# A mixture-of-experts block: the order of the loads on SyncE and one wait of TensorE changed

## The edit

SyncE loads the quarters of tile n + 4 in step n (tiles 2 and 3 ahead of the loop) where it loaded those of tile n + 2. The wait for a free buffer is the same one, that tile n + 2 (before: n) has been turned. The down weights are loaded in the step two behind the first tile of an expert's split and the gate and up weights one behind, each a step later than before. At its end SyncE waits for the quarters loaded past the last tile. On TensorE the gate of tile n waits for the silu of tile n - 1 in place of its product; the transposes behind the gate keep their own wait for that product.

```diff
+AHEAD = 4
...
                     load_slot_quarters(1, 1)
                     for n in range(0, SLOT_COLS, TAB_TILES):
                         load_slot_tab(n)
+            for n in range(2, AHEAD):
+                load_slot_quarters(n, n % 2)
             load_unit(walked(sp, NEXT_AT, SLOT_TILES + 1), 1)
...
             def expert_step(n, b):
 
-                load_slot_quarters(n + 2, b)
+                load_slot_quarters(n + AHEAD, b)
+                if not isinstance(n, int):
+                    with sp.If(walked(sp, LOAD_AT, n - 2) > 0):
+                        load_unit(walked(sp, NEXT_AT, n - 2), walked(sp, UNIT_AT, n - 2) + 2, DN_CHUNKS)
                 if not isinstance(n, int) or n > 0:
                     with sp.If(walked(sp, LOAD_AT, n - 1) > 0):
-                        load_unit(walked(sp, NEXT_AT, n - 1), walked(sp, UNIT_AT, n - 1) + 2, DN_CHUNKS)
-                with sp.If(walked(sp, LOAD_AT, n) > 0):
-                    load_unit(walked(sp, NEXT_AT, n), walked(sp, UNIT_AT, n) + 2, GU_CHUNKS)
-
-            expert_steps(sp, expert_step)
+                        load_unit(walked(sp, NEXT_AT, n - 1), walked(sp, UNIT_AT, n - 1) + 2, GU_CHUNKS)
+
+            tiles = expert_steps(sp, expert_step)
+            for b in range(2):
+                sp.wait_ge(equarters_in[b], (tiles // 2 + AHEAD // 2) * (KC * 16))
+                alone(sp)
...
                 pe.wait_ge(ehtlo_done, n + 1)
-                at_least(pe, eprod_done, n)
+                at_least(pe, esilu_done, n)
                 pe.wait_ge(lo_done, chunks)
                 up_or_gate(n, b, now, I, ps_g, egate_done)
```

## The program it belongs to

```python
def _L0_ffn_ref(hidden_states, gate_w, expert_gate_up, expert_down, ...):
    E, K, I, SI = (16, 4, 352, 1408)
    x = hidden_states.reshape(-1, H)                       # (2048, 512)
    routing_probs = softmax(x @ gate_w.T)
    topk_w, topk_idx = top_k(routing_probs, K)
    combine = (one_hot(topk_idx, E) * (topk_w / topk_w.sum(...))[..., None]).sum(1)
    shared = _silu_mul(x @ shared_gate_up.T, SI) @ shared_down.T
    shared = shared * sigmoid(x @ shared_gate_vec.T)
    def step(acc, ew):
        w_gu, w_d, cw = ew
        h = _silu_mul(x @ w_gu.T, I)
        return (acc + h @ w_d.T * cw[:, None], None)
    sparse, _ = scan(step, zeros, (expert_gate_up, expert_down, combine.T))
    return shared + sparse
```

## Where the time went without the edit

| what | us |
|---|---|
| measured, median of 3 | 1003.28 |
| the profiled execution: its own time | 999.5 |
| its span in the profile | 997.8 |
| TensorE busy in the span | 882.9 |
| VectorE busy | 536.7 |
| ScalarE busy | 396.7 |
| start of the first and of the last product of the expert stage | 404.2 and 983.0 |
| TensorE busy in 900 to 950 us, granted clock 1.00 | 47.00 |
| TensorE busy in 850 to 900 us, granted clock 0.90 | 38.41 |

### Profiler output for the unedited kernel

One profiled execution on the slowest core, in us unless ns is written; L12 is line 12 of the kernel. 1 busy time (PEld: TensorE's weight loads), 2 busy tenths in 40 slices (PEclk: granted clock), 3 DMA queues, 4 the chain that ended last, 5 costly groups with the idle time before them and its releaser, 6 DMA issues.

```text
span 997.8 us, 20641 instructions
## 1 busy us (share of the span) xinstructions
PE 882.9 (88%) x4308; PEld 762.1 (76%) x4309; DVE 536.7 (54%) x1004; ACT 396.7 (40%) x699; POOL 233.0 (23%) x248
## 2 busy tenths in 40 slices
PE   6999999999999999788797788797787798779995
PEld 4888888888888888677786777687776687678884
DVE  7888886589744554444443444444443444453542
ACT  3656744342433442342442442342442443343331
POOL 0110000007774000022231222222222222222232
PEclk9999999999999999898898898999999998899998
DMA  6879699839889480555545554655654654654443
GB/s 244 327 279 307 244 316 313 315 115 359 311 303 312 143 190 34 148 121 102 140 92 132 139 120 87 146 121 106 140 114 106 136 125 95 146 121 105 83 81 46
DMA packets 113768, 171.21 MB, mean 172 GB/s; under 512 B 22784, under 2 KB 66816, under 8 KB 113728
## 3 DMA queue, kind: packets, MB, share of 16 engines
q1 hardware_dynamic: 92144, 109.86, 37.2%
q0 software_dynamic: 21296, 60.37, 24.7%
q10 hardware_dynamic: 288, 0.52, 0.2%
HBM read 101.96 MB, written 68.75 MB: 171 GB/s over the span
## 4 chain that ended last, share of the span: by engine, by line
PE 57%; DMA 10%; issue 10%; SPq 7%; DVE 7%; DVEq 4%; ACTq 3%; ACT 2%; POOL 0%; POOLq 0%
PE ps_gu L1252 10%; PE ps_gu L1253 10%; PE ps_gu L1254 10%; DMA quarters<-sorted_rows 10%; PE ps_sy L1252 6%; PE ps_sy L1254 6%; PE ps_sy L1253 6%; SPq L403 4%; DVE weights L889 3%; DVEq L284 3%; PE ps_tr L1252 2%; SPq L374 2%; PE ps_tr L1254 2%; PE ps_tr L1253 2%; ACTq L284 2%
## 5 line engine op out<-in xcount | busy, mean ns | idle before, releaser
L1510 POOL DMA_INDIRECT out_rows<-y_ring,scatter_row x72 | 116.7, 1621 | 449.8 <-issue 372.1
L1252 PE MATMUL ps_tr<-weights,ht_hi 128*128 x288 | 108.0, 375 | 90.9 <-DVE act_buf L1195 90.7
L1189 DVE TENSOR_TENSOR at_lo<-ps_gu,at_hi 128x384 fp32r<-128x384 f32 x72 | 40.1, 557 | 230.1 <-ACT at_hi L655 230.0
L1252 PEld LDWEIGHTS ps_tr<-weights,ht_hi 128*128 128x128 f32 x288 | 61.6, 214 | 111.3 <-issue 109.6
L1252 PE MATMUL ps_gu<-sht,wsh 128*128 128x512 f32 (+1 forms) x360 | 139.9, 389 | 1.5 <-DVE sht L830 1.5
L1254 PE MATMUL ps_gu<-sht,wsh 128*128 128x512 f32 (+1 forms) x360 | 138.9, 386 | 0.0
L1253 PE MATMUL ps_gu<-sht,wsh 128*128 128x512 f32 (+1 forms) x360 | 138.9, 386 | 0.0
L1057 DVE STREAM_TRANSPOSE ht_rows<-quarters 128x512 f32<-128x512 f32 x74 | 80.3, 1087 | 93.2 <-DMA quarters<-sorted_rows 93.2
L669 ACT ACTIVATE y_ring<-ps_sy,slot_tab 128x512 f32<-128x512 f32 x72 | 49.5, 687 | 185.7 <-PE ps_sy L1254 185.7
L1253 PE MATMUL ps_tr<-weights,ht_hi 128*128 x288 | 102.2, 355 | 0.0
L1254 PE MATMUL ps_tr<-weights,ht_lo 128*128 x288 | 102.2, 355 | 0.0
(11 more groups left out here) (192 smaller groups left out, 1661.9 us busy)
## 6 DMA issues: line engine op xcount, KB each, us to landing
sh_stage<-in_sh SPq DMA_DIRECT2D x44, 768.0 KB, 5.7
sorted_rows<-empty_row POOLq DMA_DIRECT2D x21, 1088.0 KB, 7.7
stage<-in_gu SPq DMA_DIRECT2D x64, 352.0 KB, 4.2
quarters<-sorted_rows SPq DMA_DIRECT2D x296, 64.0 KB
stage<-in_dn SPq DMA_DIRECT2D x32, 256.0 KB, 4.5
h_rows<-hn_ring SPq DMA_DIRECT2D x16, 256.0 KB, 6.2
hn_ring<-h_rows SPq DMA_DIRECT2D x48, 64.0 KB, 4.7
out_rows<-acc_first SPq DMA_DIRECT2D x12, 256.0 KB, 2.9
```

The source lines that it names most:

```text
L1189: v.tensor_tensor(at_lo[:, :], ps_at[:, 0:len(DOWN) * P], at_hi[:, :], ALU.subtract).then_inc(eatlo_done, 1)
L1252: pe.matmul(dst, lhs_hi, rhs_hi, start=start, stop=False)
L1510: pool.indirect_dma_start(out, bass.IndirectOffsetOnAxis(ap=scatter_row[:, b:b + 1], axis=0), y_ring[:, b, :], None, bounds_check=TOKENS + ...
```

## Timing with the edit

Run time went down by 13.7%.

The kernel after takes 866.09 us (median of four runs, 865.48 to 867.15) against 1003.5 us before (1003.23 to 1003.78). The ratio is 0.8632, with a 95% interval of 0.8617 to 0.8647.

The account below looks back on a forecast made before the run. The prediction took late quarter loads to bound the expert stage: 71 steps, each 1.6 us shorter, give 114 us off 1003.3, so 889 us, range 872 to 918; faster 0.96, same 0.02, slower 0.02.

Parts of the forecast that it names:

- What bounds the stage, a late load that stops TensorE about twice for each expert: Expert stage: quarters stand behind weights waiting for VectorE's split; the next gate waits for the product, 83.0 us over 39 waits.
- Quarters issued about two steps, 12 us, before their turn: SyncE's queue: quarters leave once their buffer is free, in time since first issue to turn took 6.43 us.
- Weight loads a step later do no harm: SyncE's queue: weight loads start a step later, which experts of four to six tiles allow; no time given.
- The step of 6.5 to 6.6 us: Expert stage: each of 71 steps falls from 8.15 us to 6.5 to 6.6 us, 114 us off.
- the delay by VectorE's splits: Expert stage: splits still delay some steps, so a step takes 6.5 to 6.6 us, against 6.18 us undisturbed.
- the slack that the new wait gives: TensorE: the gate waits for a silu that ends early; the transpose behind it gains a gate's length of slack.
- Some may come back through the scatter-adds: Scatter-adds waited 77.7 us over 14 waits for earlier ones to land; denser loads share their engines.
- The price of this risk: Scatter-adds: at 1 us a tile lost, the kernel takes about 950 us; the range holds half of it.
- The clock, low for some microseconds after each stall: TensorE in the expert stage: after each stall the clock is low for some microseconds; no separate size given.

## Looking back

### Why the prediction was right in its mechanism and too small in its size

The measured outcome is 137.4 us less, and its main cause is the late load of a tile's quarters. SyncE issues in order, and before the change it reached the quarters of a tile only after the next expert's weight loads, which wait for VectorE's split of the tile before: its queue waited 147.4 us over 51 times for the splits, and not once after the change. One such split of the kernel before:

```profile
704.83 0.84 DVE L889 TENSOR_TENSOR weights<-stage,weights 128x704 f32 x1
```

The buffer for the next quarters was free at 698.18 us, the weight loads left at 705.90, behind this split, and the quarters at 709.34. With the loads' new order alone, and the gate's old wait, the kernel took 882.23 us: 120.2 us off. With the gate's new wait alone it took 975.92 us, 26.6 us off. The whole change took off 137.4 us, less than the 146.8 us of the two: the gate's wait is worth 26.6 us beside late quarters and about 16 us beside timely ones.

- **What bounds the stage, a late load that stops TensorE about twice for each expert: right, though the two stops are not alike.** VectorE waited for quarters 26 times before, 13 times 4.9 to 5.5 us (behind gate and up weights) and 13 times 0.7 to 1.8 us (behind down weights); TensorE's stalls behind them were 4.5 to 5.1 us and at most 1.5 us. After the change VectorE waits for no quarters and TensorE is busy for 348.91 of the 350 us from 450 to 800 us (370.33 of the 450 us from 450 to 900 us before).
- **Quarters issued about two steps, 12 us, before their turn: right in effect, the lead somewhat too long.** In the stretch read the quarters now stand 8.2 to 10.9 us between first issue and turn, against 6.43 us before, and no turn waits.
- **Weight loads a step later do no harm: right.** With them at their old steps the kernel took 867.15 us, and its stage 447.1 us against 447.3 us. They are no help there either. With the quarters back at two tiles ahead and the weights late it took 869.56 us; beside the gate's new wait, either half of the new order is enough.
- **The step of 6.5 to 6.6 us: wrong, and this is the step that failed.** The range's lower end was missed by 6 us. For the delay by VectorE's splits I took 0.3 to 0.4 us a step more than the 6.18 us read from an undisturbed stretch, with no row behind that term: in the trace of the kernel before, TensorE's waits at the splits come to 8.1 us over 14 times, 0.11 us a step. The chip gave 6.30 us; with nothing added the same sum gives 863 us. 71 times the 0.25 us between 6.55 and 6.30 is 18 of the 23 us between 889 and 866. Of the rest, 4 us are that the profiled execution of before ran that much shorter than the timed ones, and 1 us that the one of after ran longer than its median. The splits do delay the product, but TensorE doesn't see it, because of the other half of the change. The size shows in the kernel with the new loads and the gate's old wait: its step is 6.51 us, just what I had forecast for the whole. I had named the slack that the new wait gives and then priced the stage as if it weren't there.
- **Some may come back through the scatter-adds: it did not.** GpSimd waited 71.6 us over 17 waits for landings, longest 4.7 us, against 77.7 us, 14 and 6.2 us before, though the DMA engines' share rose from 0.56 (450 to 900 us) to 0.72 (450 to 800 us). ScalarE, which would pass such a wait on, waited for TensorE alone before it wrote a scaled tile. With the quarters two tiles ahead and the weights late GpSimd waited even 122.3 us over 28 times, and the stage still took 447.0 us. The price of this risk was also added up wrong: at 1 us a tile, 71 steps on top of 889 us give 960 us and not 950, so a range that ends at 918 holds less than half of it. Widening the range upward for this, and not downward, was part of the miss.
- **The clock, low for some microseconds after each stall: right in kind, and left without a number of its own.** It was inside the 8.15 us a step. Its part is about 30 us, worked out below.

How the slack works can be read from the kernel after, at a tile whose step holds a split of gate and up weights (VectorE, then TensorE):

```profile
655.26 0.87 DVE L896 TENSOR_TENSOR weights<-stage,weights 128x704 f32 x1
656.02 0.53 DVE L1202 TENSOR_TENSOR act_buf<-act_buf,ps_gu 128x352 f32<-128x352 f32 x1
656.46 2.50 DVE L896 TENSOR_TENSOR weights<-stage,weights 128x704 f32 x3
```

```profile
655.93 0.39 PE L1261 MATMUL ps_sy<-weights,at_lo 96*128 x1
656.17 0.32 PE L1259 MATMUL ps_tr<-weights,ht_hi 128*128 x1
...
658.08 0.49 PE L1397 MATMUL ps_gu<-ident,act_buf 128*128 128x128 f32 x3
```

The product runs to 656.02 + 0.53 = 656.55 us, a chunk of the split having gone first. The last down matmul starts at 655.93 and the next gate at 656.17, before the product has ended. With the old wait it would have had to stand until after 656.55 us. The transposes, which do need the product, follow at 658.08, 1.5 us after it.

The clock's part can be read too. In the kernel before, one matmul of the gate follows the other like this (columns: start us, duration us), first ahead of a stall and then behind it:

```profile
700.62 0.32 PE L1254 MATMUL ps_tr<-weights,ht_lo 128*128 x1
...
700.78 0.32 PE L1252 MATMUL ps_tr<-weights,ht_hi 128*128 x1
...
717.71 0.42 PE L1252 MATMUL ps_tr<-weights,ht_hi 128*128 x1 [4.50 <-DVE act_buf L1195]
...
718.14 0.33 PE L1254 MATMUL ps_tr<-weights,ht_lo 128*128 x1
718.30 0.44 PE L1252 MATMUL ps_tr<-weights,ht_hi 128*128 x1
...
719.13 0.50 PE L1252 MATMUL ps_tr<-weights,ht_hi 128*128 x1
...
719.42 0.50 PE L1253 MATMUL ps_tr<-weights,ht_hi 128*128 x1
```

Ahead of the stall starts are 0.16 us apart. TensorE then stood for 4.50 us up to 717.71. Behind it the first starts are again 0.16 us apart (718.14 and 718.30), and within 1 us of the restart they are 0.29 us apart: from there the lower of the two levels, 1.2 GHz, is granted for most of the rest of this tile's gate. The granted clock of the stretch from 450 to 900 us was 0.93 before, and from 450 to 800 us it was 1.00 after: without stalls it stays at 2.4 GHz. In the kernel before, the granted clock was 0.50 in 15 stretches of the expert stage, two at its start (stalls of 3.6 us) and one at each of the 13 stalls of 4.5 to 5.1 us; at 11 of these it fell while TensorE still stood, at two (this one among them) just after the restart. They last 78.5 us together, and TensorE was busy in 59.2 us of them. At the full clock this work would take half, so the clock's part is about 30 us (an estimate from these figures). The other 9 of the 39.0 us of busy time that vanished are not clock. Part of them will be the modelled ends: a matmul ahead of a wait counts with its whole 0.39 us where one followed by another takes 0.23 us. The kernel with the new loads and the gate's old wait has 849.4 us of busy time and the kernel after 843.9 us, 5.5 us less, both at a granted clock of 1.00 from 450 to 800 us.

The Trainium skill, "TensorE: Matmul & The Clock Gate", section "Wait — 56ns, not 53.3ns?", gives the distance of two matmuls as the columns over 1.2 GHz when cold and over 2.4 GHz plus about 2.5 ns when warm; for 352 columns that is, as an estimate by that page, 293 and 149 ns. The trace agrees for the low level with 0.29 us, and for the high one it has 0.16 us, some 10 ns more than the page's rule gives.

The Trainium skill, "DMA: Bandwidth & Descriptors", section "Issuing engines are not separate DMA queues", says that transfers share the same 16 DMA engines whichever engine starts them. By this the denser loads and the scatters meet after the change; the trace's share of 0.72 with scatter waits of 71.6 us (77.7 us before) shows that there was room.

### What to carry to other kernels

On an engine that only issues loads, an instruction that waits holds back all that follow it. Put the load that is needed next ahead of the one that waits for a fresh event, or let the wait be for an event of a step ago; here either was enough beside the gate's new wait, and the deeper lead bought no time, only margin (8.2 us or more from issue to turn in the stretch read, in place of 5.2 us).

When the sum of a change is made, price each part with the others already in place: the same one-line wait of the gate was worth 26.6 us alone and about 16 us on top of the loads. And where the change brings the bounding engine to 98% busy, the step to forecast is that engine's own length, read from a stretch without waits, with additions only for waits that still end at something it needs.

### What the runs showed of the hardware that was not expected

Removing 93.4 us of idle time brought another 30 us or so from the clock (an estimate: half of the 59.2 us in which TensorE worked at a granted clock of 0.50), 0.3 us for each microsecond of idle time. Short stalls of TensorE, 13 of 4.5 to 5.1 us here, cost clearly more than their own length, because most of the matmuls of the next few microseconds start 0.29 us apart in place of 0.16 us. These and two of 3.6 us at the start of the stage had a stretch at the low clock; the 26 waits of 0.4 to 1.5 us had none of their own.

Loading more densely didn't lengthen what others waited for. The median from issue to landing of the gate and up weights rose from 4.2 to 5.6 us, while that of the down weights stayed at 4.5 us, and no engine waited longer in all for a transfer (GpSimd 71.6 us for scatters against 77.7 us, VectorE none for quarters against 84.6 us).
